# Twelve fields of eleven lanes, shared edge blocks and a written-out counting stage in a graph kernel

### What does this kernel compute?

```python
deg = segment_sum(ones, rows, n) + 1.0
dinv = rsqrt(deg)[:, None]
h = x @ W_in + b_in                      # x is the layer-normalised input
for l in range(4):
    h_scaled = h * dinv
    msg = segment_sum(h_scaled[cols], rows, n) * dinv
    z = relu((h + msg) @ Wl[l] + bl[l] + mean(h) @ Wg[l] + bg[l])
    h = layernorm(z) * gamma[l] + beta[l]
```

### What was edited?

A word now packs positions of a tile and not tiles: field e // 11 holds the source e of a tile, and each of the 49 tiles has 11 lanes in the word. The word is 540 wide in place of 640, and 12 fields are in use where there were 10. The window of edge blocks of a tile is 18 in place of 19. Two tiles in turn share one run of 35 source one-hots; the second tile's window begins 13 to 17 blocks after the first's, and TensorE reads that step from memory. The destination one-hots are made in one instruction, a tile ahead, in two buffers. The expansion on ScalarE has 12 instructions of 49 x 11 elements that write runs of 11 bytes. The inverse root and the bias of the input rows are made on GpSimd. The row sums that the copy of the words accumulated are dropped, and the test of them with them. The loop over eight tiles is written out on all engines. The load of the context weights (1 MB) moves from before the counting stage to behind it, since they now share memory with the words.

```diff
 NB = -(-NE // P)
 CH = -(-NB // P)
-WIN = 19
+WIN = 18
+STEP_LO, STEP_HI = 13, 17
+SLOTS = STEP_HI + WIN
+PAIRS = T // 2
 COLS = -(-NB // WIN) * WIN
 PK = 5
+LANES = 11
+PARTS = -(-P // LANES)
+WP = -(-T * LANES // 4) * 4
+HALFP = WP // 2
 FIELDS = -(-T // PK)
 W = PK * P
 HALF = W // 2
-PARTS = 10
 MG = 4
...
-DIV = -(-1024 // PK)
+DIV = -(-2048 // LANES)
...
-        def columns(eng, step):
+        def columns_all(step):
 
             step(0, 0, 0)
-            with eng.Fori(0, MLOOP) as i:
+            for i in range(MLOOP):
                 for k in range(1, 2 * MG + 1):
                     step(i * (2 * MG) + k, k, i)
 
...
-            sp.dma_start(Wg_s[:], Wg.rearrange("l (k p) f -> p (l k) f", p=P)).then_inc(wts_in, 16)
...
             def layer_weights():
                 sp.dma_start(Wl_s, Wl.rearrange("l (k p) f -> p l k f", p=P)).then_inc(wl_in, 16)
+                sp.dma_start(Wg_s, Wg.rearrange("l (k p) f -> p (l k) f", p=P)).then_inc(wl_in, 16)
...
+            root_own = Steps(pool, xroot_step)
+            for m in range(T):
+                root_own.at(m * CR)
+                pool.wait_ge(xvar_ready, m + 1)
+                if m:
+                    pool.wait_ge(xn_ready, m)
+                root_own.done(nc.gpsimd.tensor_scalar(xsd[:], xmv[:, 1:2], EPS, 1.0, ALU.add, ALU.mult))
+                root_own.done(nc.gpsimd.tensor_scalar(xneg[:], xmv[:, 0:1], -1.0, 1.0, ALU.mult, ALU.mult))
+                root_own.wait()
+                root_own.done(nc.gpsimd.tensor_tensor(xrs[:], xsd[:], half_c[:], ALU.pow))
+                root_own.wait()
+                nc.gpsimd.tensor_tensor(xnb_bias[:], xneg[:], xrs[:], ALU.mult).then_inc(xscale_ready, 1)
+                assert root_own.k == CR
...
             x_own = Steps(dve, dve_x)
 
+            def freed(m, slot):
+
+                q = m // 2 - 1
+                return 2 * q * WIN + (slot + 1 if slot < STEP_LO else WIN + min(slot - STEP_LO, WIN - 1) + 1)
+
+            def relative(m):
+
+                start = dve.value_load(starts[0:1, m:m + 1], min_val=0, max_val=COLS - WIN)
+                v.tensor_scalar(drel[m % 2][:], dstf[:, ds(start, WIN)], tile_base[:, m:m + 1], None,
+                                ALU.subtract).then_inc(drel_ready, 1)
+
+            def hot_rows(m):
+
+                if m > 1:
+                    dve.wait_ge(hot_used, (m - 1) * WIN)
+                dve.wait_ge(drel_ready, m + 1)
+                v.tensor_tensor(hot_d[m % 2], rep[:], drel[m % 2][:].unsqueeze(1).to_broadcast([P, P, WIN]),
+                                ALU.is_equal).then_inc(hot_d_ready, 1)
+
+            first_block = [None]
+
             def hots(m, k, i):
-                start = dve.value_load(starts[0:1, ds(m, 1)], min_val=0, max_val=COLS - WIN)
                 x_own.at(m * CX)
-                x_own.done(v.tensor_scalar(drel[:], dstf[:, ds(start, WIN)], tile_base[:, ds(m, 1)], None, ALU.subtract))
-
-                def hot_part(j0, j1):
-
-                    if k or j0:
-                        dve.wait_ge(hot_used, m * WIN + j1)
-                    return v.tensor_tensor(hot_d[:, :, j0:j1], rep[:, :, j0:j1],
-                                           drel[:, j0:j1].unsqueeze(1).to_broadcast([P, P, j1 - j0]), ALU.is_equal)
-                for j in range(WIN):
-                    if j == PARTS:
-                        hot_part(PARTS, WIN)
-                    dve.wait_ge(hot_used, m * WIN + j + 1)
-                    ins = v.tensor_scalar(hot_s[:, j, :], iota_w[:], src_col[:, ds(start + j, 1)],
-                                          src_w[:, ds(start + j, 1)], ALU.is_equal, ALU.mult)
-                    if j == 0:
-                        x_own.wait()
-                        ins = hot_part(0, PARTS)
-                    ins.then_inc(hot_ready, 1)
-                    if j == 1:
+                if m % 2 == 0:
+                    first_block[0] = dve.value_load(starts[0:1, m:m + 1], min_val=0,
+                                                    max_val=COLS - (SLOTS if m < T - 1 else WIN))
+                if m == 0:
+                    relative(0)
+                slots = range(WIN) if m % 2 == 0 else range(WIN, SLOTS)
+                for at, j in enumerate(slots):
+                    if m > 1:
+                        dve.wait_ge(hot_used, freed(m, j))
+                    v.tensor_scalar(hot_s[:, j, :], iota_w[:, 0:WP], src_col[:, ds(first_block[0] + j, 1)],
+                                    src_w[:, ds(first_block[0] + j, 1)], ALU.is_equal, ALU.mult).then_inc(hot_ready, 1)
+                    if m == 0 and at == 0:
+                        hot_rows(0)
+                    if at == 1:
 
                         dve.wait_ge(x_in if k else x0_in, 32 if k else 16)
                         x_own.done(v.bn_stats(xst[:], X[:, m, :]))
-                    if j == 2:
+                    if at == 2:
                         x_own.hold()
+                        if k:
+                            dve.wait_ge(xscale_ready, m)
                         v.bn_aggr(xmv[:], xst[:]).then_inc(xvar_ready, 1)
-                    if k and j == 4:
+                    if k and at == 6:
                         mask(m - 1, (k - 1) % 2)
-                    if j == 10:
-                        dve.wait_ge(xstd_ready, m + 1)
-
-                        if k:
-                            dve.wait_ge(xn_ready, m)
-                        x_own.done(v.reciprocal(xrs[:], xsd[:]))
-                    if j == 11:
-                        x_own.wait()
-                        v.tensor_scalar(xnb_bias[:], xmv[:, 0:1], xrs[:], -1.0, ALU.mult, ALU.mult).then_inc(xscale_ready, 1)
+                    if m < T - 1 and at == 9:
+                        relative(m + 1)
+                    if m < T - 1 and at == 12:
+                        hot_rows(m + 1)
                 assert x_own.k == CX
 
             def mask(m, a):
...
-                for f in sorted(range(FIELDS), key=lambda f: f % 4):
-                    t0, nt = spans(f)
+                for f in sorted(range(PARTS), key=lambda f: f % 4):
+                    n = min(LANES, P - f * LANES)
                     if f < 4:
                         hold(act, masks_ready, m * 4 + f + 1)
-                    ins = a.activation(stage[h][:, t0:t0 + nt, slot, :], masked8[:, f % 4, 0:nt, :, f // 4], ACT.Copy,
+                    counts = masked8[:, f % 4, 0:T * LANES, f // 4].rearrange("p (t s) -> p t s", s=LANES)
+                    ins = a.activation(stage[h][:, :, slot, f * LANES:f * LANES + n], counts[:, :, 0:n], ACT.Copy,
                                        saturate=False)
                 ins.then_inc(staged, 1)
 
...
-                act.wait_ge(xvar_ready, m + 1)
-                a.activation(xsd[:], xmv[:, 1:2], ACT.Sqrt, bias=eps_c[:]).then_inc(xstd_ready, 1)
                 if k:
...
-                act.wait_ge(hot_used, (m + 2) * WIN)
+                act.wait_ge(hot_used, (m + 1) * WIN)
 
                 for half in range(2):
-                    ins = a.activation(words[:, k % 2, half * HALF:(half + 1) * HALF],
-                                       bank[k % 2 * 2 + half][:, 0:HALF], ACT.Copy,
-                                       accum_out=rowsum[:, ds(m * 2 + half, 1)])
+                    ins = a.activation(words[:, k % 2, half * HALFP:(half + 1) * HALFP],
+                                       bank[k % 2 * 2 + half][:, 0:HALFP], ACT.Copy)
                 ins.then_inc(words_ready, 1)
-            columns(act, extract)
...
                 if k:
                     pe.wait_ge(words_ready, m)
+                block = 0
+                if m % 2:
+                    block = pe.value_load(steps[0:1, m // 2:m // 2 + 1], min_val=STEP_LO, max_val=STEP_HI)
+                ready = m // 2 * SLOTS + (STEP_HI if m % 2 else 0)
                 for j in range(WIN):
                     if k and j == TURN_AT:
                         turn(m - 1)
                     if k and j == PRODUCT_AT:
                         product(m - 1)
-                    pe.wait_ge(hot_ready, m * WIN + j + 1)
+                    if j == 0:
+                        pe.wait_ge(hot_d_ready, m + 1)
+                    pe.wait_ge(hot_ready, ready + j + 1)
                     for half in range(2):
-                        ins = mm(bank[k % 2 * 2 + half][:, 0:HALF], hot_d[:, :, j],
-                                 hot_s[:, j, half * HALF:(half + 1) * HALF], start=j == 0, stop=j == WIN - 1)
+                        ins = mm(bank[k % 2 * 2 + half][:, 0:HALFP], hot_d[m % 2][:, :, j],
+                                 hot_s[:, block + j, half * HALFP:(half + 1) * HALFP], start=j == 0, stop=j == WIN - 1)
                     ins.then_inc(hot_used, 1)
                 if k:
                     degrees(m - 1, k - 1)
```

(106 more changed lines are left out.)

### What did one profiled run look like?

The page is one execution under the profiler, slowest core; times in us unless marked ns, Lnnn a source line. Parts: engine busy times, 40 slices in busy tenths (PEclk is TensorE's granted clock), DMA queues, the critical chain, the costliest instruction groups (busy, mean ns, idle before and its releaser), DMA issues.

```text
span 3297.5 us, 56169 instructions
## 1 busy us (share of the span) xinstructions
PE 3125.1 (95%) x17421; PEld 1816.3 (55%) x17421; DVE 1983.3 (60%) x5304; ACT 849.6 (26%) x1934; POOL 70.7 (2%) x168
## 2 busy tenths in 40 slices
PE   5888888699999999999999999999999999979998
PEld 4666666344444444444444444444444444468887
DVE  7999999755545545545554545555566666645554
ACT  4677777511111111111111111111111111123322
POOL 0000000000000000000000000000000000000010
PEclk9899998799999999999999999999999999989999
DMA  4222122321222222222212222222222222110000
GB/s 135 80 80 80 53 68 80 107 68 68 76 70 68 68 68 68 74 72 68 68 68 69 72 74 68 68 68 73 74 85 79 79 79 84 64 36 17 19 17 17
DMA packets 134135, 225.42 MB, mean 68 GB/s; under 512 B 12277, under 2 KB 106596, under 8 KB 134018
## 3 DMA queue, kind: packets, MB, share of 16 engines
q1 hardware_dynamic: 131666, 217.53, 20.4%
q0 software_dynamic: 2352, 6.40, 0.8%
HBM read 178.17 MB, written 45.74 MB: 68 GB/s over the span
## 4 chain that ended last, share of the span: by engine, by line
PE 92%; issue 2%; DVE 2%; ACT 1%; DMA 1%; SPq 1%; DVEq 0%; ACTq 0%; POOL 0%; POOLq 0%
PE bank L1361 62%; PE bank L1231 9%; PE bank L1441 5%; PE bank L1435 5%; PE bank L1319 4%; PE bank L1249 2%; PE bank L1217 2%; PE bank L1309 1%; PE bank L1247 1%; PE bank L1255 1%; DMA tab<-in_x 1%; DVE region L670 1%; PE bank L1242 0%; DVE region L701 0%; ACT tab L1120 0%
## 5 line engine op out<-in xcount | busy, mean ns | idle before, releaser
L1361 PE MATMUL bank<-tab,region 128*128 128x512 f16 x9604 | 2143.3, 379 | 11.2 <-DMA region<-adjacency 11.0
L1361 PEld LDWEIGHTS bank<-tab,region 128*128 128x128 fp8e4 x9604 | 940.4, 98 | 1063.0 <-DVE tab L790 17.6
L1231 PE MATMUL bank<-region 128*128 128x320 bf16 x1862 | 315.5, 319 | 50.1 <-DVE region L670 48.6
L670 DVE TENSOR_SCALAR region<-iota_w,src_col,src_w 128x640 bf16<-128x640 int16 x931 | 361.3, 438 | 0.0
L1043 ACT ACTIVATE tab<-region 128x640 fp8e4<-128x640 uint8 x490 | 307.3, 712 | 19.1 <-DVE region L701 19.1
L891 DVE SCALAR_TENSOR_TENSOR region<-bank,c_back,bias 128x256 f32<-128x256 f32 x196 | 94.8, 484 | 351.3 <-PE bank L1319 351.3
L1231 PEld LDWEIGHTS bank<-region 128*128 128x128 f16 x1862 | 232.0, 144 | 124.3 <-DVE region L670 96.4
L1147 ACT ACTIVATE sd<-mv,eps_c 128x1 f32<-128x1 f32 x196 | 57.7, 295 | 811.9 <-DVE mv L898 811.9
L886 DVE TENSOR_TENSOR region<-bank,region 128x256 f16<-128x256 f32 x196 | 83.2, 425 | 286.5 <-ACT region L1143 286.5
L1143 ACT ACTIVATE region<-bank 128x256 f16<-128x256 f32 x196 | 75.3, 384 | 566.8 <-PE bank L1309 566.8
L1435 PE MATMUL bank<-tab 128*128 128x384 f32 (+1 forms) x544 | 178.2, 487 | 2.6 <-DMA b_s<-in_L_ffn_b 2.6
(11 more groups left out here) (194 smaller groups left out, 2141.6 us busy)
## 6 DMA issues: line engine op xcount, KB each, us to landing
region<-adjacency SPq DMA_DIRECT2D x196, 784.0 KB, 4.3
adjacency<-tab SPq DMA_DIRECT2D x12, 3136.0 KB, 14.0
region<-in_x POOLq DMA_DIRECT2D x48, 128.0 KB, 2.3
out<-region SPq DMA_DIRECT2D x48, 128.0 KB, 1.7
tab<-in_x SPq DMA_DIRECT2D x1, 6016.0 KB
tab<-in_L_ffn_W SPq DMA_DIRECT2D x4, 512.0 KB, 4.4
Wg_s<-in_L_gnn_Wg SPq DMA_DIRECT2D x1, 1024.0 KB
region<-in_L_gnn_Wl SPq DMA_DIRECT2D x1, 1024.0 KB, 5.5
```

The costliest lines, as they stand in the source:

```text
L670: ins = v.tensor_scalar(hot_s[:, j, :], iota_w[:], src_col[:, ds(start + j, 1)], src_w[:, ds(start + j, 1)], ALU.is_equal, ALU.mult)
L1231: ins = mm(bank[k % 2 * 2 + half][:, 0:HALF], hot_d[:, :, j], hot_s[:, j, half * HALF:(half + 1) * HALF], start=j == 0, stop=j == WIN - 1)
L1361: ins = mm(acc[a][:, :], A_s[:, a, m, :], tab[:, here + m, :], start=m == 0, stop=m == T - 1)
```

### What were the times without the change?

| | us |
|---|---|
| time, median of 3 | 3293.0 |
| the profiled execution | 3299.2 (span 3297.5) |
| TensorE busy from 300 to 500 us (counting stage) | 171.0 |
| VectorE busy in it | 191.5 |
| ScalarE busy in it | 150.0 |
| GpSimd busy in it | 0.0 |
| granted TensorE clock in it | 0.95 |

### What was expected?

VectorE was to pace the counting stage at about 9.0 us a tile, taken as 9.35 with three engines close; 48 x (11.52 - 9.35) = 104 us plus about 4 at the start gave 3293 - 108 = 3185 us, range 3160 to 3225.

### Did it help?

The edit saved 2.7% of the run time.

The kernel after takes 3204.5 us (median of four runs, 3204.2 to 3208.6) against 3293.8 us before: a ratio of 0.9732, 95% interval 0.9715 to 0.9748. It is 89 us faster; 3185 us was forecast, with 3160 to 3225 as the range. The traces are of one execution each, of 3299.2 us before and 3208.6 after, some 5 and 4 us above these medians.

What follows compares the result with a forecast made beforehand.

Steps and rivals of the forecast that it cites:

- The loop gaps: Counting stage: each turn of the eight-tile loop loses 4.9 us on TensorE; written out, these gaps go.
- VectorE's work: Counting stage: narrower one-hot rows and masks, fewer rows and one destination one-hot bring VectorE to about 9.0 us a tile.
- The expansions: ScalarE, counting stage: twelve expansions of 539 elements take about as long as ten before, 6.28 us a tile.
- rival: ScalarE's 11-byte runs make each expansion half as long again, ring 11.9 us, kernel about 3307 us; slower had chance 0.03.
- ScalarE's ring: Counting stage: masks, expansion, normalise and words in turn take about 8.7 us a tile, close behind VectorE.
- TensorE (forecast about 8.5 us a tile): Counting stage: TensorE needs about 8.5 us a tile, its weight loads not shrinking with the columns.
- 9.35 us a tile, an allowance for three engines close together: Counting stage: three engines this close disturb each other, so 9.3 to 9.4 us a tile instead of about 9.0.
- 4 us at the start from 1 MB less to load: Before the first tile: 1 MB of weights leaves the transfers, saving about 4 us.
- The context weights (1 MB) loaded behind the stage: After the counting stage: the moved load should hide under the making of the first table.
- GpSimd's chain of root and bias: Counting stage: GpSimd's chain, with a power at 550 ns, takes some 1.5 us and has 8 us of slack.

### Why was the prediction right in direction and range, and 19.5 us too low?

The main cause of the gain: the counting stage, which VectorE had paced, went from 11.55 to 9.71 us a tile. From the second to the last of its 49 tiles that is 87 of the 89 us. With only the loop written out the old kernel took 3269.7 us, so 24 us were the loop's jump and 65 us the smaller work (540-wide words, 17.5 one-hot rows a tile for 19, fewer instructions). The reason that it was not more: after the change ScalarE's expansions, and TensorE's work that waits for them, set the pace, and VectorE no longer does. One more one-hot row per tile on VectorE, 16 us of work, left the time at 3206.2 us against 3204.5, while turning (transposing) the normalised rows ahead of the degree products gave 18 us (3186.0) and expanding in whole rows gave 18 us (3186.2).

- **The loop gaps (forecast 4.9 us per eight tiles, 29 us).** Right in kind. With the loop written out alone the time fell by 24 us; in the traces the stage ended 28 us earlier, at 10.92 us a tile for 11.55. The forecast was read from an execution 5 us above the median, which is about as much as the difference. No gap appeared in the straight line: the longest wait of TensorE for issue there was 0.3 us, where it had been 6.8.
- **VectorE's work (forecast 9.0 us a tile).** Right in sum by two errors that cancelled. A row was to fall from 0.35 to 0.30 us in proportion to its width; it fell to 0.33 (seven rows of 540 take 2.41 us), which is 0.5 us a tile more than forecast. The one destination one-hot was to take 1.75 us; it takes 1.27 from its start to the next, 0.5 less, where the two before took 1.81. With the turn moved ahead of the degree products and the expansions in whole rows, 3176.1 us, VectorE was busy 99.6 and 99.8 of two stretches of 100 us and the pace was 9.05. By the Trainium skill (VectorE: DVE Perf Modes, the section on the TRN2 errata) an operation has a fixed part of 58 cycles beside elements over the mode's factor, at 0.96 GHz; with its factor of four for single-source 16-bit work that makes, as an estimate, 26 ns less for 100 elements fewer. The trace agrees on the difference: 437 and 415 ns, 22 less. It does not agree on the level, which by the same formula would be 201 ns for 540 elements and by the fixed part of about 150 cycles that the section gives as measured 297. By the two widths in the trace, width was the smaller part of a row's cost, and scaling all of it by the width was the mistake.
- **The expansions (forecast 6.28 us for all twelve).** Missed: 6.86, as against 6.28 for ten before. The forecast scaled the elements and left the 11-byte runs to its rival, the way in which the kernel would have become slower. Writing as many bytes in rows of 128 took 6.45 us a tile, and the kernel 3186.2 us: 0.41 of the missing 0.58 us is the runs, and the rest comes with twelve instructions in place of ten. The Trainium skill (VectorE: DVE Perf Modes, the errata table) gives ScalarE 224 cycles and one per element at 1.2 GHz, which makes, as estimates, 613 ns for 512, 636 for 539 and 720 for 640; the traces have 615 to 618, 690 to 691 and 723 to 724. The middle one, with short runs, alone stands out, by 54 ns. The rival had the right place and the wrong size: it let each expansion take half as long again, for a kernel at 3307 us (its 12 x 0.8 is 9.6 us and not 9.5, which makes 3312), and the runs cost 8%.
- **ScalarE's ring (forecast 8.7 us, under VectorE's 9.0).** This is the step that failed. The ring was drawn through masks, expansion, normalising and words, and it left out the way through TensorE: end of expansion, 49 degree products (1.37 us), mean product, turn, copy, next expansion. Round that way the trace shows 9.44 us from the start of one tile's expansions to the next in two turns running, with ScalarE waiting 1.2 us a tile on the mean. Turning the rows ahead of the degree products took the pace from 9.71 to 9.22 us a tile and the time to 3186.0 us.
- **TensorE (forecast about 8.5 us a tile).** Right: with both edits it was busy 94.6 and 94.9 of two stretches of 100 us, at 9.05 us a tile 8.6.
- **9.35 us a tile, an allowance for three engines close together.** It measured 9.71. The allowance named no wait, and that it came near was in part luck: it stood in for a loop that the prediction had not drawn. The extra 0.36 us over 48 tiles is 17 us. With 3.5 us missing at the start, and 1.4 gained because the pace before was 11.55 and not 11.52, that is about the miss of 19.5.
- **4 us at the start from 1 MB less to load.** Missed: 0.5 us. VectorE still waited for the input rows, until 41.8 us before and until 41.3 after.
- **The context weights (1 MB) loaded behind the stage, hidden under the first table.** Right: TensorE's wait for the first adjacency row grew by 2.7 us, and the end of the first table kept its 89.5 us.
- **GpSimd's chain of root and bias (forecast 1.5 us, with 8 us of slack).** Right: it ran from 311.03 to 312.57 us in one tile, after an idle time of 7.9 us. Moving the root back to ScalarE and VectorE gave 3208.2 us against 3204.5, no difference beyond the spread. This part of the change brought nothing that can be told from it.

### What carries over to other kernels?

Before the busiest engine of a stage is made lighter, write down each closed loop of waits that joins the others, engine by engine in program order, and add up each one: the next limit is a loop, not the next busiest engine, and work queued in front of a small hand-over (here the degree products ahead of a 0.4 us turn) counts in it. Price short instructions as a fixed part plus a part by width, from two widths in the trace: here a row 100 narrower saved 0.02 us, a row fewer saved 0.33, and two destination one-hots made as one saved 0.5. A test that adds a little work to the suspected engine settles cheaply whether it still sets the pace.

### What had not been expected of the hardware

GpSimd's power of 128 x 1 took 1.97 us, not 0.6, in tiles where VectorE's masks began about 0.45 us after it. In the kernel with the turn moved and the expansions in whole rows its median was 1967 ns; in the kernel after it was 592. Two cases, the kernel after first and the one with both edits second:

```profile
311.67 0.55 POOL L610 TENSOR_TENSOR xrs<-xsd,half_c 128x1 f32<-128x1 f32 x1
311.73 1.49 DVE L766 TENSOR_SCALAR later<-later 128x1080 uint16<-128x1080 uint16 x4 [0.19 <-ACT later L1125]
```

```profile
312.24 1.97 POOL L610 TENSOR_TENSOR xrs<-xsd,half_c 128x1 f32<-128x1 f32 x1
312.69 1.49 DVE L766 TENSOR_SCALAR later<-later 128x1080 uint16<-128x1080 uint16 x4
```

In the second, the masks begin inside the power and it ends with them, at 314.2; in the first they begin in its first 0.06 us and it is not held. The other tiles say the same. With both edits the masks began 0.42 to 0.46 us after the power in 39 of 49 tiles, and 36 of these powers took 1.96 or 1.97 us; in 9 tiles they began later, and none was held. In the kernel after they began within the first 0.2 us in 43 tiles, and none of these powers took over 0.65 us; the one that they met at 0.44 us took 1.97. An early start is not always harmless: with the turn moved alone, 7 of 14 powers met in the first 0.2 us took 2.00 or 2.01 us. The masks take 1.49 us in both cases shown, so VectorE loses nothing. The Trainium skill (GPSIMD Engine Reference, Specifications) says that GpSimd shares its SBUF interfaces with VectorE, with contention when VectorE runs in a 2-port mode; the held power fits that, but no run shows in which mode the masks run, and why the moment of their start decides stays open.
